# Attention stage: the last group's queries and the key shift ahead of the last batch's residual, ScalarE's row squares in groups 0 and 1

## What was changed

VectorE: in group 6 the order was the last part of group 5 (the product of `Y` with the root `rr2`, the residual, two small additions), the largest key and the shift, the queries, and the copy of the shift's row. It becomes: the queries, the largest key and the shift, the product, the copy of the row, the residual and the additions. In group 0 the centring stands as before behind the sum, and the output matrix `MM` is taken behind the queries of group 1 and not behind the centring of group 0. In group 1 the sum of the input's squares and its root come ahead of the scaling of the squares' sums `vv3`.

ScalarE: the input's squares (`square_x`) move from group 1 to the end of group 0. The 27 row squares of a residual were taken as 7 and 6 in group 6, and 7 and 7 in the next turn's group 0. They become 4 at the end of group 6, 9 and 7 in group 0, and 7 in group 1. GpSimd: the root for the gate comes behind 21 scatters, not 17.

```diff
 # ScalarE, batch
                     if post2 and g == 0 and b <= NB:
-                        square_h2(par, 13, 20)
-                    if pre and g == 1 and b >= 0:
-                        square_x(b)
+                        square_h2(par, 4, 13)
+                    if post2 and g == 1 and b <= NB:
+                        square_h2(par, 20, CH)
...
-                    if post1 and g == 6:
-                        act.wait_ge(z["p_ms"], b)
-                        square_h2(1 - par, 0, 7 if b < NB else MOST_ACT)
...
+                    if pre and g == 0 and b >= 0:
+                        square_x(b)
                     if post2 and g == 0 and b <= NB:
-                        square_h2(par, 20, CH)
-                    if post1 and g == 6 and b < NB:
-                        square_h2(1 - par, 7, 13)
+                        square_h2(par, 13, 20)
+                    if post1 and g == 6:
+                        act.wait_ge(z["p_ms"], b)
+                        square_h2(1 - par, 0, 4 if b < NB else MOST_ACT)
 # GpSimd
-            MOST = 17
+            MOST = 21
 # VectorE
+            def sum_squares(cp, b):
+                dve.wait_ge(z["f_sq"], b + 2)
+                cp.after(ve.reduce_sum(vv[:, CH:2 * CH], SQ[:, :, :], AX))
+
             def root_x(cp, b, par, post1):
                 fs = FS[1 - par]
-                dve.wait_ge(z["f_sq"], b + 2)
-                cp.after(ve.reduce_sum(vv[:, CH:2 * CH], SQ[:, :, :], AX))
...
-                    if pre and g == 6:
-                        max_keys(b + 1, 3)
-                        ...   # and the shift, f_nk
                     if pre and g == 2 and b >= 0:
                         scale_x(b, par)
                     if grp or post1 and g == 0:
                         queries(b, par, g, grp, post1)
+                    if post1 and g == 1:
+                        dve.wait_ge(z["p_m"], b)
+                        ve.tensor_tensor(MM[:, :], PS[:, TA, 0:CX], bout_s[:, :], ALU.add).then_inc(z["p_mc"], 1)
...
                     if pre and g == 0 and b >= 0:
                         sum_x(cp, b, par, h)
+                    if pre and g == 0 and b >= 0:
+                        centre_x(b, par)
+                    if pre and g == 1 and b >= 0:
+                        sum_squares(cp, b)
+                    if pre and g == 1 and b >= 0:
+                        root_x(cp, b, par, post1)
                     if post2 and g == 1:
                         dve.wait_ge(z["p_v2s"], b - 1)
...
-                    if pre and g == 0 and b >= 0:
-                        centre_x(b, par)
-                    if post1 and g == 0:
-                        dve.wait_ge(z["p_m"], b)
-                        ve.tensor_tensor(MM[:, :], PS[:, TA, 0:CX], bout_s[:, :], ALU.add).then_inc(z["p_mc"], 1)
-                    if pre and g == 1 and b >= 0:
-                        root_x(cp, b, par, post1)
...
                     if pre and g == 5:
                         max_keys(b + 1, 2)
-                    if post1 and g == 5:
+                    if pre and g == 6:
+                        max_keys(b + 1, 3)
+                        ...   # and the shift, f_nk
+                    if post1 and g == 6:
                         if not is_last(b):
                             dve.wait_ge(z["p_pow"], b)
                         dve.wait_ge(z["p_yg"], b)
                         ve.tensor_tensor(Y[:, :, :], Y[:, :, :], bc(rr2[:, :].unsqueeze(2), [CP, CH, CX]), ALU.mult
                                          ).then_inc(z["p_yn"], 1)
-
+                    if pre and g == 6:
+                        dve.wait_ge(z["f_nkr"], b + 2)
+                        ve.tensor_copy(parts(NKR[1 - par][0:2, 0:P]), PS[0:2, TA, 0:P]).then_inc(z["f_wrow"], 1)
+                    if post1 and g == 6:
                         dve.wait_ge(scat[1 - par], (h + par - 1) * (16 * CH) + 16)
                         ...   # the residual h2, LG, ms
-                    if pre and g == 6:
-                        dve.wait_ge(z["f_nkr"], b + 2)
-                        ve.tensor_copy(parts(NKR[1 - par][0:2, 0:P]), PS[0:2, TA, 0:P]).then_inc(z["f_wrow"], 1)
```

More of the change, by code:

```diff
@@ L1612, in _ @@
                 if n == 3:
+                    sum_squares(cp0, -1)
                     root_x(cp0, -1, 1, False)
@@ L1809, in batch @@
                         max_keys(b + 1, 2)
-                    if post1 and g == 5:
+                    if pre and g == 6:
+                        max_keys(b + 1, 3)
+                        dve.wait_ge(z["f_kmx"], TURNS * (b + 2))
+                        cp.after(ve.reduce_max(NK[1 - par][:, :], KM[:, :], AX))
+                        cp.after(ve.tensor_scalar(NK[1 - par][:, :], NK[1 - par][:, :], -1.0, None, ALU.mult))
+                        cp.after(ve.tensor_scalar(NKP[:, 0:1].bitcast(I32), NK[1 - par][:, :].bitcast(I32), UPPER, None,
+                                                  ALU.bitwise_and))
+                        ve.tensor_tensor(NKP[:, 1:2], NK[1 - par][:, :], NKP[:, 0:1], ALU.subtract
+                                         ).then_inc(z["f_nk"], 1)
+                    if post1 and g == 6:
                         if not is_last(b):
@@ L1815, in batch @@
                                          ).then_inc(z["p_yn"], 1)
+                    if pre and g == 6:
+                        dve.wait_ge(z["f_nkr"], b + 2)
+                        ve.tensor_copy(parts(NKR[1 - par][0:2, 0:P]), PS[0:2, TA, 0:P]).then_inc(z["f_wrow"], 1)
+                        assert cp.n == PRE, cp.n
+                    if post1 and g == 6:
                         dve.wait_ge(scat[1 - par], (h + par - 1) * (16 * CH) + 16)
@@ L1832, in batch @@
                             tail.after(ve.reduce_sum(vv3[:, MOST_ACT:CH], rest, AX))
-                    if pre and g == 6:
-                        dve.wait_ge(z["f_nkr"], b + 2)
-                        ve.tensor_copy(parts(NKR[1 - par][0:2, 0:P]), PS[0:2, TA, 0:P]).then_inc(z["f_wrow"], 1)
-                        assert cp.n == PRE, cp.n
             all_batches(dve, batch, halves=True)
```

## The computation

```python
def _L0_attn_ref(x, t, w_qkv, mem_kv, w_out, b_out, g_out, g_pre):   # x: 16 x 3213 x 64
    xn = rmsnorm(x, g_pre)
    q, k, v = jnp.split(xn @ w_qkv, 3, axis=-1)       # 4 heads of 32
    ...
    k = concatenate([mk, k]); v = concatenate([mv, v])
    q = softmax(q, axis=-2) * SCALE                   # over a head's 32 values
    k = softmax(k, axis=-1)                           # over all tokens of a batch
    context = einsum('bhdn,bhen->bhde', k, v)
    out = einsum('bhde,bhdn->bhen', context, q)
    ...
    return rmsnorm(out @ w_out + b_out, g_out) + x

h = h + _L0_attn_ref(_layernorm(h), ...)
h = h + _L0_ffn_ref(_layernorm(h), ...)               # begins with softmax(x @ gate_w + gate_b), argmax
```

## The kernel as it stood

| | |
|---|---|
| median of 3 runs | 2803.7 us (2801.25 to 2807.59) |
| the profiled execution | 2803.17 us, its span 2801.3 us |
| busy share of the span | TensorE 82%, VectorE 72%, ScalarE 57%, GpSimd 45% |
| 1490 to 1590 us, in the attention stage | TensorE 85.76 us, VectorE 85.41 us, ScalarE 65.76 us, GpSimd 76.20 us busy of 100.00 |
| granted TensorE clock in those 100 us | 0.80 of full speed |

### Profiler output for the unedited kernel

How to read it: one execution, slowest core, us unless ns; L and a number is a source line. 1 busy time by engine, 2 the same in 40 slices (tenths; PEclk the granted TensorE clock), 3 DMA queues, 4 the chain that set the end, 5 groups by cost and what they waited for, 6 DMA issues and landing times.

```text
span 2801.3 us, 53992 instructions
## 1 busy us (share of the span) xinstructions
PE 2299.5 (82%) x18477; PEld 1629.0 (58%) x18477; DVE 2003.5 (72%) x4542; ACT 1599.8 (57%) x4013; POOL 1249.4 (45%) x1141
## 2 busy tenths in 40 slices
PE   7999999999999998698888888888870566666663
PEld 5777677667776776476666666666660333333331
DVE  6777777776877776678888888888863466656664
ACT  3555555555555554366667666676660565555553
POOL 1000111001101010003777777777777577777777
PEclk9999999999999999697788887888875788888886
DMA  5323323233332233001211121111111233332221
GB/s 114 101 75 89 89 79 91 79 84 87 85 91 84 82 92 78 18 18 40 49 38 41 45 49 35 32 34 41 31 19 31 62 89 85 83 86 70 63 60 29
DMA packets 211249, 178.32 MB, mean 64 GB/s; under 512 B 104162, under 2 KB 189393, under 8 KB 211042
## 3 DMA queue, kind: packets, MB, share of 16 engines
q1 hardware_dynamic: 176162, 158.92, 21.4%
q0 software_dynamic: 34880, 16.62, 3.1%
HBM read 114.99 MB, written 73.50 MB: 67 GB/s over the span
## 4 chain that ended last, share of the span: by engine, by line
PE 38%; issue 22%; POOL 21%; DVE 9%; DMA 6%; ACT 3%; POOLq 1%; SPq 1%; DVEq 0%; ACTq 0%
PE PS L602 34%; POOL slots_scratch L1296 16%; DMA out<-OE,IDX 5%; POOL out L1326 4%; PE PS L672 2%; ACT S L1029 1%; PE PS L651 1%; DVE QT L1889 1%; DVE QT L1886 1%; DVE QT L1888 1%; DVE OE L1890 1%; DVE QT L1879 1%; PE PS L656 1%; DVE QT L1883 1%; ACT L1029 1%
## 5 line engine op out<-in xcount | busy, mean ns | idle before, releaser
L1296 POOL DMA_INDIRECT slots_scratch<-ROW,SLOT x432 | 534.7, 1238 | 129.8 <-issue 129.8
L1326 POOL DMA_INDIRECT out<-OE,IDX x436 | 460.9, 1057 | 149.4 <-issue 117.0
L1386 DVE SCALAR_TENSOR_TENSOR TS<-S,PA 128x448 f32<-128x448 f32 x448 | 269.0, 621 | 126.9 <-ACT S L1029 126.2
L1029 ACT ACTIVATE S<-PS,b2c 128x448 f32<-128x448 f32 (+1 forms) x560 | 316.9, 629 | 66.9 <-PE PS L602 65.2
L1029 ACT ACTIVATE RX<-R 126x64 f32<-126x64 f32 x436 | 156.3, 429 | 280.1 <-DMA WE<-experts_scratch 214.7
L602 PE MATMUL PS<-WQ,XNT 64*119 64x128 f32 x2592 | 298.0, 338 | 19.3
L1283 POOL COPY XB<-XNt 77x128 f32<-77x128 f32 x96 | 50.0, 521 | 567.6 <-PE PS L602 475.1
L602 PEld LDWEIGHTS PS<-WQ,XNT 64*119 64x119 f32 x2592 | 221.1, 215 | 106.1 <-PE PS L602 70.4
L602 PE MATMUL PS<-H,w2c 64*128 64x224 f32 x2240 | 281.6, 379 | 0.0
L1270 POOL TENSOR_TENSOR strs<-st,halfneg 77x8 f32<-77x8 f32 x26 | 42.5, 1636 | 459.0 <-DVE st L1359 459.0
L602 PE MATMUL PS<-TS,w3c 128*64 128x224 f32 x2240 | 234.4, 356 | 0.0
(11 more groups left out here) (244 smaller groups left out, 5126.6 us busy)
## 6 DMA issues: line engine op xcount, KB each, us to landing
PA<-in_x_pad SPq DMA_DIRECT2D x224, 145.0 KB, 3.0
PB<-in_x_pad SPq DMA_DIRECT2D x224, 116.0 KB, 2.9
WE<-experts_scratch SPq DMA_DIRECT2D x109, 193.5 KB
slots_scratch<-zeros SPq DMA_DIRECT2D x96, 178.5 KB, 2.9
R<-slots_scratch SPq DMA_DIRECT2D x109, 133.9 KB
X<-h_scratch SPq DMA_DIRECT2D x16, 803.2 KB
out<-ROW SPq DMA_DIRECT2D x16, 803.2 KB
h_scratch<-OT SPq DMA_DIRECT2D x112, 112.0 KB, 1.9
```

The lines of the kernel that those rows point to most:

```text
L1029: return nc.scalar.activation(o, i, f, **kw)
L1296: gp.indirect_dma_start(out=slots_d[:, :], out_offset=bass.IndirectOffsetOnAxis(ap=SLOT[par][:, j:j + 1], axis=0), in_=ROW[par][:, j, :], ...
L1326: gp.indirect_dma_start(out=out_rows, out_offset=bass.IndirectOffsetOnAxis(ap=IDX[q][:, k4:k4 + 1], axis=0), in_=OE[q][:, k4, :], in_offse ...
L1386: ve.scalar_tensor_tensor(TS[0:m, c, :].rearrange("p (r w) -> p r w", w=HW), S[0:m, c, :].rearrange("p (r w) -> p r w", w=HW), 1.0, views( ...
```

## Forecast, written ahead of the run

VectorE, nearly without idle time, was to set the pace at about 53 us a batch; of its three waits, 74.8 us, 64 were taken: 2803.7 - 64 = about 2740 us, range 2715 to 2775.

## On the chip

Faster: a run takes 1.2% less time than it did.

| | before | after |
|---|---|---|
| median of the runs compared | 2805.48 us (2801.25 to 2807.59, 4 runs) | 2769.97 us (2764.55 to 2777.92, 4 runs) |
| ratio | | 0.9878, 95% interval 0.985 to 0.9905 |
| span of the profiled execution | 2801.3 us | 2762.7 us |
| VectorE, TensorE busy, whole span | 2003.5, 2299.5 us | 2003.9, 2294.3 us |
| GpSimd, ScalarE busy, whole span | 1249.4, 1599.8 us | 1250.5, 1598.1 us |

The kernel is 35.5 us faster by the medians, 1.2%. The busy times of the engines differ by 0.3% or less; what is gone is time in which they waited for each other.

What follows compares the result with a forecast made beforehand.

Steps and rivals of the forecast that it cites:

- three of about 1 us: TensorE's new waits replacing 4.78 us: for the key shift's copy, the next batch's context, and ScalarE before the first keys.
- 4 to 6 us ahead: TensorE's expected lead in group 0 once the 4.78 us wait goes, more if the clock holds.
- Three waits of VectorE: VectorE's waits for the key shift's row, output matrix and input squares: 23.5, 24.8 and 26.5 us, 74.8 us in all.
- 64 us of it as the gain: Part of VectorE's 74.8 us taken as won, since ScalarE's 23 row squares left for groups 0 and 1 can delay outputs.
- nearly without a gap: VectorE in the attention stage, its three waits covered, sets the pace at about 53 us a batch.
- The forecast turn of 53 us: Attention-stage time a batch with VectorE setting the pace, against about 58 us before.
- The feared side: ScalarE's remaining squares hold first outputs and next keys, TensorE stays slow; 1 us a batch net loss, 2819 us; slower 0.05.

## Review

### Why the prediction was right in direction and too large in size

The forecast was 2740 us, 64 us less, in a range of 2715 to 2775 us; the kernel took 2769.97 us, 35.5 us less. Faster was right, and the time lies in the range, near its slow end. That it does is owed to the width of the range: two steps of the reasoning behind 2740 us do not hold, as said below.

**The main cause.** The gain comes from the new order of group 6: VectorE makes the queries and the key shift ahead of the product and the residual, 2.25 and 1.96 us, and TensorE no longer stands still for 4.78 us a turn. With VectorE's new order of group 6 and ScalarE's row squares moved, and the gate's root behind 17 scatters as before, the kernel took 2775.61 us against 2800.24 us, 24.6 us less. With only the other moves of groups 0 and 1 (the output matrix, the input's squares and their root) it took 2800.17 us, nothing less, and TensorE's wait of 4.78 us was still there. With all of them and 17 scatters it took 2750.6 us, 49.6 us less. So those other moves are worth 25 us, but only once TensorE is ahead. With the new group 6 and without them TensorE waited 17.4 us in eleven turns for the normalised input, which VectorE makes behind ScalarE's squares; the kernel before had no such wait. Of the 49.6 us the change keeps 35.5, since it also puts the gate's root behind 21 scatters. The row squares were not put back by themselves, so their own part in the 24.6 us is not shown.

**TensorE's wait goes and smaller ones come: right.** It was said that the wait of 4.78 us ahead of the last transposes would turn into three of about 1 us and put TensorE 4 to 6 us ahead. The profile after has 1.59 us for the shift's row, where 0.37 us stood before, and 1.05 us for ScalarE's first keys, where 0.66 us stood, and a new one for the context's matrix, 0.5 to 1.5 us in eleven turns and 4.8 us once at the end of the stage. TensorE came from the transposes to the first outputs in 18.3 us, 4.75 us less than with its wait.

The slower clock stayed for group 0, whose 24 projection matmuls took 3.82 us before and after, at a granted clock of 0.50 of full speed (1.2 of 2.4 GHz). It came later and went earlier: the transposes took 0.57 in place of 1.02 us, and the projection matmuls of group 1 2.31 in place of 3.22 us. In the turn compared here that paid for the smaller waits and no more.

**What TensorE won did not all reach the turn.** The ordinary turn went from 57.93 to 54.71 us, 3.2 us less and not 4.75. Behind the first outputs TensorE now waits 0.94 us for a copy that VectorE makes behind the gate, and 0.75 in place of 0.18 us for queries, 1.5 us together. The forecast had no such waits.

**Three waits of VectorE as the measure of the gain: wrong.** The sum took 74.8 us of three VectorE waits as the ceiling and 64 us of it as the gain. With only the moves in groups 0 and 1 two of these waits, 44.9 us in the stretch looked at, vanished, and the time did not move: VectorE waited 40.1 us for the queries' exponentials where it had waited 6.1 us. With the new group 6 and without those moves VectorE waited 56.1 us for ScalarE's squares and the kernel was 24.6 us faster all the same. The same fourteen turns of each kernel, from one copy of the shift's row to another:

| | 14 turns | VectorE busy | VectorE not busy | TensorE not busy |
|---|---|---|---|---|
| before | 812.4 us | 699.0 us | 113.3 us | 105.1 us |
| only the moves in groups 0 and 1, 17 scatters | 812.9 us | 697.7 us | 115.2 us | 101.9 us |
| new group 6 and row squares, 17 scatters | 789.9 us | 695.1 us | 94.8 us | 81.5 us |
| all moves, 17 scatters | 759.6 us | 694.8 us | 64.8 us | 68.2 us |
| all moves, 21 scatters (the change) | 776.5 us | 694.9 us | 81.6 us | 75.5 us |
| all moves, 24 scatters | 820.3 us | 695.8 us | 124.5 us | 98.6 us |

VectorE's work is nearly the same in all six, so the whole of its idle time must fall with the time. What does not follow is that a wait on the list, taken away, takes its length off the turn: another grew in its place as long as TensorE was late.

**GpSimd was left out: the largest piece of the 30 us that were missed.** The forecast said that VectorE would run nearly without a gap. It waits 2.55 us in an ordinary turn, 26.8 us in all, for GpSimd's root of the gate, a wait that the profile before did not have at all. The change did two things to this root. It put four more scatters ahead of it, at 1.4 to 1.9 us from one to the next, so that it began 3 us after its input was ready. And it made that input behind the root of the input's squares, so that only 5.1 us lie between input and use, where 12.4 us lay before; the root takes 4.67 us. With 17 scatters in place of 21 and nothing else changed the kernel took 2750.6 us, 19.4 us less by the medians and some 15 us by the ratios (0.9824 against 0.9878); with 24 it took 2810.57 us, slower than before the change. The forecast turn of 53 us is nearly met with 17: 53.5 us, against 54.7 us in the changed kernel and 57.9 us before.

**The rest, some 10 us above the forecast even with 17 scatters.** How it divides is not shown. The root then runs beside VectorE's product of the input, takes 6.45 us where it took 4.67 us, and leaves a wait of 1.44 us, 12.9 us in nine turns. And some turns are longer than the steady one by a spell at the slower clock: with 17 scatters one of fourteen took 58.8 us and four about 56 us; in the changed kernel three took 59.9 us, and 18 projection matmuls of group 5 took 3.72 us there and 2.20 us in an ordinary turn. The waits of TensorE ahead of them, 0.74 and 0.46 us, are also found in ordinary turns (0.75 and 0.46 us), so what decides between the two is not shown; no run was made on it.

**The feared side did not come in the steady turns.** It was said that the row squares which ScalarE now makes in groups 0 and 1 might hold the outputs. TensorE has no wait for ScalarE ahead of an output matmul in the fourteen turns. Behind them, in the last outputs of the stage, it waits 4.24 us at 2052.82 us, where 2.25 us stood before.

### What to carry to other kernels

In a pipeline of several engines a sum of one engine's waits is no measure of what a reordering gives: ask whose lateness each wait records, and whether another wait will grow when it goes. Here it paid to move first what the engine with the longest single wait was waiting for, TensorE's 4.78 us. When an order is made tighter, list every engine whose result the sped-up engine reads next, the lightly loaded one too, and compare the time at which its input is ready with the time at which its queue comes to it; here one small operation behind four more scatters took back 15 to 19 of 50 us. The room for it is the time from its input to its use, and a move of the input narrows it as well (12.4 us before, 5.1 us after). Two sets of moves can be worth nothing and 25 us alone and 50 us together, so a part that shows no gain by itself is judged again on top of the other.

### What the runs showed of the hardware

GpSimd's root (a power of 119x27 values) for the gate took 4.64 to 4.69 us in all turns of the kernel before and of the one with the new group 6 and without the moves in groups 0 and 1. It took 6.42 to 6.46 us in all turns but the last of the two kernels with those moves and 17 scatters, in which VectorE's product `XN` (1.95 us, both inputs in SBUF) ran at its start: 1.78 us longer, about what was left of that product (it ended at 1500.25 us, 1.91 us after the root had started). In the changed kernel, where it began at 1504.83 us behind that product, it took 4.67 us beside VectorE's reductions and small products. The Trainium skill, "SBUF — State Buffer", section "Who interferes with whom", says that a VectorE instruction with two SBUF inputs contends with a GpSimd instruction that reads SBUF. The trace agrees where `XN` ran at the root's start, by 6.45 against 4.67 us. It shows nothing of the kind for a shorter product with both inputs in SBUF that began inside the root of 4.67 us in the changed kernel and took the 0.69 us that it also took elsewhere:

```profile
1505.83 0.69 DVE L1669 TENSOR_TENSOR QN<-QE,rq 119x512 f32<-119x512 f32 x1
```

A scatter beside such a product is often longer too. In the changed kernel those at 1481.88 and 1484.00 us took 1.81 and 1.79 us, most others 1.08 us, while VectorE ran the product and the residual from 1480.49 to 1484.83 us; but the one at 1480.50 us, at the start of the same product, took 1.08 us. From 1250 to 2000 us 61 of the 93 scatters that met one of VectorE's large products (1.94 us and more, both inputs in SBUF) within their first 1.08 us took over 1.15 us, and the 93 took 1.63 us in the mean. None of the 24 that met one of its large reductions (1.94 us) there did, and they took 1.08 us in the mean. This was read off the timelines only and not tried by itself.
